# A macaron block on eight cores: the first mixture of experts with a token-major plain second layer, weight splits on VectorE, a joint state space and norms in one operation

## The diff under test

In the first mixture alone the second layer becomes plain float32 and token-major for every expert (the hidden block is the stationary factor, the weights move), so each result is scaled by a per-token gate and added to x directly; all biases of the second layer come in one small matmul. The hidden features are kept unsplit in a buffer for all experts. The first layer of experts 0 and 1 is plain. VectorE makes the first-layer weights' high and low parts (`first_split`) and the second-layer low parts, ScalarE the second-layer high ones; GpSimd's splits and adds are gone. In the second mixture VectorE does the adds. The matmuls that prepare the state space move into the first mixture. In the state space, pairs of per-tile operations become one of 256 columns. Each norm subtracts the mean and scales in one operation.

```diff
+PLAIN_FIRST = (0, 1)
+FIRST_SPLITS = [2, 3, 4, 5, 6, 7, 8, 0, 1]
+SECOND_SPLITS = list(range(1, LAST))
...
         def _(pool):
-            def low_of(k):
-                layer, q = SPLITS[k]
-                wait_high(pool, k)
-                pool.tensor_tensor(wt(w_lo, layer, q), wt(w_raw, layer, q), wt(w_hi, layer, q).bitcast(F32),
-                                   ALU.subtract).then_inc(lo_split, 1)
...
-            mixture(0)
+            setup()
             state_space()
-            mixture(1)
+            setup_mixing()
...
         def _(act):
+            def mixture_first():
+                router(0)
                 for j in range(PAIRS):
+                    act.wait_ge(f_z, j + 1)
+                    hidden_of(j).then_inc(f_h, 1)
                     if j == 0:
+                        gate_tanh_logits(0)
+                    if j == DIFF_AT[0]:
+                        gate_tanh_diff(0)
+                    if j in HIGH_AT:
+                        second_high(HIGH_AT[j])
...
         def _(dve):
+            def normed(n, r):
                 for t in range(TILES):
                     dve.wait_ge(ln_stats, TILES * n + t + 1)
-                    dve.tensor_scalar(tile(xc, t), tile(x, t), mv[:, t, 0:1], None, ALU.subtract).then_inc(ln_xc, 1)
...
+                    dve.tensor_scalar(tile(xh, t), tile(x, t), mv[:, t, 0:1], r[:, t:t + 1], ALU.subtract, ALU.mult)\
+                        .then_inc(ln_xh, 1)
...
+            def first_split(k):
+                q = FIRST_SPLITS[k]
+                wait_first(dve, q)
+                dve.tensor_copy(wt(w_hi, 1, q), raw(1, q)).then_inc(w1_hi_made, 1)
+                dve.wait_ge(w1_hi_made, k + 1)
+                dve.tensor_tensor(wt(w_lo, 1, q), raw(1, q), wt(w_hi, 1, q).bitcast(F32), ALU.subtract)\
+                    .then_inc(w1_split, 1)
+            def take(q):
+                dve.wait_ge(f_y, q + 1)
+                for t in range(TILES):
+                    if q:
+                        dve.wait_ge(f_added, f_adds(q) - TILES + t + 1)
+                    dve.scalar_tensor_tensor(tile(x, t), tile(y[q % Y_BANKS], t), half_gates[:, t, q:q + 1], tile(x, t),
+                                             ALU.mult, ALU.add).then_inc(f_added if q < LAST else x_done, 1)
...
+            def mixture_first():
+                norm(LN_MIX[0])
+                dve.wait_ge(early_loaded, 16)
+                turned_split(0)
+                gate_logits(0)
+                gate_top(0)
+                first_split(0)
+                gate_softmax(0)
+                first_split(1)
+                gate_weights(0)
+                dve.wait_ge(gate_half, 1)
+                take(0)
+                first_split(2)
+                take(1)
+                first_split(3)
+                gate_rows(0)
+                take(2)
+                second_low(0)
+                first_split(4)
+                take(3)
+                take_bias()
+                second_low(1)
+                first_split(5)
+                take(4)
...
+                second_low(4)
+                first_split(8)
+                take(7)
+                second_low(5)
+                second_low(6)
+                take(8)
...
         def _(pe):
+            def mixture_first():
+                turn(LN_MIX[0], (xh_T_act, xh_T_dve))
+                router(0)
+                def first(j):
+                    if j >= Z_BANKS:
+                        pe.wait_ge(f_h, j + 1 - Z_BANKS)
+                    q = j // 2
+                    if q in PLAIN_FIRST:
+                        if j % 2 == 0:
+                            wait_first(pe, q)
...
+                        plain_first(j).then_inc(f_z, 1)
+                    else:
+                        pe.wait_ge(w1_split, FIRST_SPLITS.index(q) + 1)
+                        split_first(j).then_inc(f_z, 1)
+                def second(q):
...
+                    pe.wait_ge(f_h, 2 * q + 2)
+                    if q >= Y_BANKS:
+                        pe.wait_ge(f_added, f_adds(q - Y_BANKS) + TILES)
+                    for t in range(TILES):
+                        for i in range(IT):
+                            last = pe.matmul(tile(y[q % Y_BANKS], t), h_of(q, i, t * P, (t + 1) * P), raw(2, q, i),
+                                             start=i == 0, stop=i == IT - 1)
+                    last.then_inc(f_y, 1)
...
                 for j in range(PAIRS):
                     if j + LOOKAHEAD < PAIRS:
+                        first(j + LOOKAHEAD)
...
+                    if j == SETUP_AT:
+                        pe.wait_ge(f_added, TILES * (BIAS_BEHIND + 2))
+                        setup()
+                    if j % 2:
+                        second(j // 2)
...
-WARM = {"a": 14, "r": 18, "l": 18, "c": 11, "h": 12, "m": 18, "router": 1, "start": 8}
+WARM = {"a": 8, "r": 18, "l": 18, "c": 11, "h": 12, "m": 18, "start": 8}
```

More of the change, by code:

```diff
@@ L39, with is_split @@
 W_BC_PARTS = ((0, E // 2), (E // 2, E - 1))
-POOL_ADDS = LAST - 2
-H_BUFS = 4
 SPLIT_BUFS = 3
[L47 to L60, removed]
+PLAIN_FIRST = (0, 1)
+FIRST_SPLITS = [2, 3, 4, 5, 6, 7, 8, 0, 1]
+SECOND_SPLITS = list(range(1, LAST))
+def is_split(j):
+    return j // 2 in SECOND_SPLITS
+HI_ON_SCALAR = {j for j in range(PAIRS) if is_split(j) and j % 2}
 EARLY = {}
@@ L132, in macaron_kernel, with h_of, h_pair @@
         eps_col, eps2_col = sb("eps_col", [P, 1]), sb("eps2_col", [P, 1])
-        xc, xh = sb("xc", [P, TOK]), sb("xh", [P, TOK])
+        xh = sb("xh", [P, TOK])
         xT, xT_hi, xT_lo = sb("xT", [P, TOK]), sb("xT_hi", [P, TOK], F32R), sb("xT_lo", [P, TOK], F32R)
-        h = [sb(f"h{n}", [P, 2 * TOK]) for n in range(H_BUFS)]
+        hidden = sb("hidden", [P, Q, IT * TOK])
+        def h_of(q, i, lo=0, hi=TOK):
+            return hidden[:, q, i * TOK + lo:i * TOK + hi]
+        def h_pair(j):
+            return hidden[:, j // 2, (j % 2) * 2 * TOK:(j % 2 + 1) * 2 * TOK]
         h_hi = [sb(f"h_hi{n}", [P, 2 * TOK], F32R) for n in range(SPLIT_BUFS)]
@@ L140, in macaron_kernel @@
         acc = sb("acc", [P, TOK])
-        weighted = [sb(f"weighted{n}", [P, TOK]) for n in range(E - 1)]
+        weighted = [sb(f"weighted{n}", [P, TOK]) for n in range(2)]
         w_bc = sb("w_bc", [P, E - 1, TOK])
@@ L170, in macaron_kernel @@
         xT_pad = sb("xT_pad", [P, TOK + 1])
-        r_relu, r_sq, r_gate, r_t = (sb(n, [P, TOK]) for n in ("r_relu", "r_sq", "r_gate", "r_t"))
+        r_relu, r_sq, r_gate, r_t = (h_of(0, i) for i in range(IT))
         ones, nhalf = sb("ones", [P, P]), sb("nhalf", [P, S])
@@ L233, in macaron_kernel, with wait_first, f_adds, splits_before @@
         stored = sem("stored")
[L235 to L274, removed]
+        def wait_first(eng, q):
+            eng.wait_ge(w1_first_loaded if q == 0 else w_loaded[q], 16)
+        def f_adds(q):
+            return TILES * (q + (q > BIAS_BEHIND))
+        split_pairs = [j for j in range(PAIRS) if is_split(j)]
+        def splits_before(j):
+            return sum(p < j for p in split_pairs)
+        def split_buffer(j):
+            return split_pairs.index(j) % SPLIT_BUFS
+        def buffer_freed(eng, j):
+            n = split_pairs.index(j) - SPLIT_BUFS
+            if n >= 0:
+                eng.wait_ge(y_step, split_pairs[n] + 1)
         block = ctx.enter_context(nc.Block())
@@ L288, in _ @@
                     sp.dma_start(side[:, :], side_in).then_inc(side_loaded, 16)
[L289 to L296, removed]
+            sp.wait_ge(wT_read, 2)
+            sp.dma_start(w_rows[:, :], wT[1:Q, :]).then_inc(w_stored, 16)
+            sp.wait_ge(w_stored, 16)
+            for n, (e0, e1) in enumerate(W_BC_PARTS):
+                rows = w_rows[e0:e1, :].unsqueeze(0).to_broadcast([P, e1 - e0, TOK])
+                sp.dma_start(w_bc[:, e0:e1, :], rows).then_inc(w_bc_loaded[n], 16)
             for t in range(TILES):
@@ L379, in deviation_then_tables, with router @@
                 act.preload_act_table_set(tables)
[L381 to L404, removed]
-                layer, q = SPLITS[k]
-                act.wait_ge(w_loaded[q], 16)
-                act.activation(wt(w_hi, layer, q), wt(w_raw, layer, q), ACT.Copy).then_inc(hi_split, 1)
-            def mixture(f):
-                if f == 0:
-                    high_of(0)
+            def router(f):
                 for t in range(TILES):
@@ L416, in mixture, with gate_tanh_logits, gate_tanh_diff, hidden_of @@
                 act.activation(r1[0:RH, :], SA[0:RH, 0:TOK], ACT.Relu, bias=ep("br1", RH)).then_inc(router_relu, 1)
+            def gate_tanh_logits(f):
+                act.wait_ge(logits_read, f + 1)
+                act.activation(th[:, :, :], lg[:, :, :], ACT.Tanh, scale=0.5).then_inc(gate_tanh, 1)
+            def gate_tanh_diff(f):
+                act.wait_ge(gate_diff, f + 1)
+                act.activation(th_diff[:, :], diff[:, :], ACT.Tanh, scale=0.25).then_inc(gate_tanh, 1)
+            def hidden_of(j):
```

(150 more changed lines are left out.)

419 lines of the change are left out of this document (179 added, 240 removed).

## What the kernel has to compute

```python
x = x + 0.5 * mixture(layernorm(x))      # x: (8, 256, 128)
x = x + state_space(layernorm(x), gamma, beta, ...)
x = x + 0.5 * mixture(layernorm(x))      # the same weights again
x = x + 0.5 * channel_mix(layernorm(x))
x = x + splat_attention(layernorm(x))
x = x + 0.5 * channel_mix(layernorm(x))

def mixture(x):                          # I = 512, E = 8 experts, K = 2
    gates = softmax(relu(x @ Wr1 + br1) @ Wr2 + br2)
    tg, ti = top_k(gates, 2);  tg = softmax(tg / 2)
    out = silu(x @ Ws1 + bs1) @ Ws2 + bs2
    for e in range(8):
        h = silu(x @ We1[e] + be1[e]) @ We2[e] + be2[e]
        out = out + sum(tg * (ti == e))[:, None] * h
    return out

def state_space(xn, ...):                # xn already normed once; it is normed again
    xb, z = split(norm(xn) @ W_in);  x_act = silu(conv3(xb) + conv_b)
    delta = softplus(x_act @ W_xp @ W_dt + b_dt)
    h = scan(exp(delta * A), delta * (x_act @ W_Bg @ W_Bp) * x_act)
    y = (x_act @ W_Cg @ W_Cp) * h + x_act * D_skip
    return (y * silu(z)) @ W_out + xn
```

## Baseline

| what | value |
|---|---|
| time, median of 3 runs | 119.58 us (118.53, 119.58, 121.55) |
| profiled execution: span of the slowest core (2) | 118.6 us |
| spans of the other cores | 114.5 to 117.8 us |
| busy share: TensorE / VectorE / ScalarE / GpSimd | 85% / 74% / 59% / 34% |
| chain that ended last: TensorE / VectorE / ScalarE | 55% / 25% / 6% |
| the first layer's first product; the logits reach VectorE | 10.06 us; 12.63 us |

### Its profile

How to read it: one execution, slowest core, us unless ns; L and a number is a source line. 1 busy time by engine, 2 the same in 40 slices (tenths; PEclk the granted TensorE clock), 3 DMA queues, 4 the chain that set the end, 5 groups by cost and what they waited for, 6 DMA issues and landing times.

```text
span 118.6 us, 2095 instructions; the slowest of 8 cores (114.5 to 118.6 us)
## 1 busy us (share of the span) xinstructions
PE 101.1 (85%) x701; PEld 93.9 (79%) x701; DVE 87.3 (74%) x258; ACT 70.2 (59%) x150; POOL 40.9 (34%) x50
## 2 busy tenths in 40 slices
PE   6929999816993499979799989999999999998990
PEld 6816999706992499969689859999999998986880
DVE  4625698999899999587237846988879849574851
ACT  4532659940597028823399468677777765597540
POOL 1008757991189353960059300000026720000000
PEclk9999999996799959997699999999999999999999
DMA  4799999700161000000000000000800000000001
GB/s 87 160 312 311 301 311 345 267 3 0 46 197 78 0 0 0 6 0 0 0 0 6 0 0 3 0 0 3 303 12 0 3 8 0 0 0 0 0 0 47
DMA packets 2635, 8.32 MB, mean 70 GB/s; under 512 B 304, under 2 KB 832, under 8 KB 2496
## 3 DMA queue, kind: packets, MB, share of 16 engines
q1 hardware_dynamic: 2624, 8.19, 22.5%
HBM read 8.04 MB, written 0.15 MB: 69 GB/s over the span
## 4 chain that ended last, share of the span: by engine, by line
PE 55%; DVE 25%; ACT 6%; DMA 5%; issue 5%; SPq 1%; DVEq 0%; ACTq 0%
PE z L835 6%; PE z L841 6%; PE z L838 6%; DMA w_raw<-w 5%; PE y L835 4%; PE z L827 4%; DVE h_lo L619 4%; PE y L838 4%; PE y L841 4%; DVE h_hi L617 3%; PE y L874 2%; PE y L904 1%; PE SA L920 1%; DVE acc L655 1%; PE SF L925 1%
## 5 line engine op out<-in xcount | busy, mean ns | idle before, releaser
L393 ACT ACTIVATE h<-z,early_params 128x256 f32<-128x256 f32 x72 | 29.9, 471 | 19.1 <-PE z L841 18.8
L313 POOL TENSOR_TENSOR w_lo<-w_raw,w_hi 128x512 fp32r<-128x512 f32 x16 | 21.7, 1368 | 16.8 <-ACT w_hi L407 16.3
L619 DVE TENSOR_TENSOR h_lo<-h,h_hi 128x512 fp32r<-128x512 f32 x28 | 25.1, 897 | 1.8 <-ACT h_hi L402 1.0
L835 PE MATMUL z<-xT_hi,w_hi 128*128 128x256 f32 x72 | 23.3, 323 | 0.0
L841 PE MATMUL z<-xT_hi,w_lo 128*128 128x256 f32 x72 | 21.9, 305 | 0.0
L838 PE MATMUL z<-xT_lo,w_hi 128*128 128x256 f32 x72 | 21.9, 305 | 0.0
L307 POOL TENSOR_TENSOR acc<-acc,weighted 128x256 f32<-128x256 f32 x12 | 11.0, 918 | 29.0 <-DVE weighted L638 28.0
L835 PEld LDWEIGHTS z<-xT_hi,w_hi 128*128 128x128 f32 x72 | 15.2, 211 | 1.4 <-issue 1.2
L838 PEld LDWEIGHTS z<-xT_lo,w_hi 128*128 128x128 f32 x72 | 15.4, 214 | 0.1
L841 PEld LDWEIGHTS z<-xT_hi,w_lo 128*128 128x128 f32 x72 | 15.4, 214 | 0.0
L835 PE MATMUL y<-h_hi,w_hi 128*128 128x256 f32 x40 | 12.3, 308 | 2.1 <-DVE h_lo L619 2.1
(11 more groups left out here) (228 smaller groups left out, 200.2 us busy)
## 6 DMA issues: line engine op xcount, KB each, us to landing
w_raw<-w SPq DMA_DIRECT2D x9, 512.0 KB, 10.9
side_params<-side SPq DMA_DIRECT2D x1, 1221.0 KB, 15.7
w_bc<-w_rows SPq DMA_DIRECT2D x2, 512.0 KB, 4.8
w_bc<-w_rows SPq DMA_DIRECT2D x2, 384.0 KB, 5.3
x_res<-x SPq DMA_DIRECT2D x1, 128.0 KB, 2.5
out<-x_res SPq DMA_DIRECT2D x2, 64.0 KB, 2.0
early_params<-early SPq DMA_DIRECT2D x1, 107.0 KB, 3.0
w_rows<-wT SPq DMA_DIRECT2D x2, 8.0 KB
```

The lines of the kernel that those rows point to most:

```text
L313: pool.tensor_tensor(wt(w_lo, layer, q), wt(w_raw, layer, q), wt(w_hi, layer, q).bitcast(F32), ALU.subtract).then_inc(lo_split, 1)
L393: last = act.activation(h[n % H_BUFS][:, n2 * TOK:(n2 + 1) * TOK], z[n % Z_BANKS][:, n2 * TOK:(n2 + 1) * TOK], ACT.Silu, bias=bias1(q, i + ...
L619: dve.tensor_tensor(h_lo[buf][:, :], h[n % H_BUFS][:, :], h_hi[buf][:, :].bitcast(F32), ALU.subtract)\
L835: pe.matmul(dst, hi, m_hi, start=start, stop=False)
```

## Measured

Change in run time: -8.2%.

| | before | after |
|---|---|---|
| time, median | 119.81 us (118.53 to 121.55, 4 runs) | 109.82 us (109.78 to 110.29, 4 runs) |
| ratio | | 0.918, 95% interval 0.912 to 0.924 |
| profiled execution: span of its slowest core | 118.6 us | 108.2 us (its time 110.29 us) |
| busy: TensorE / VectorE / GpSimd | 101.1 / 87.3 / 40.9 us | 99.9 / 71.0 / 8.1 us |
| x complete after the first mixture | 53.84 us | 44.32 us |

"x complete" is the start of the next norm's statistics on the slowest core. The kernel is 8.2% faster. Of 10.4 us of span, 9.5 us were won in the first mixture and 0.8 us in the state space; from there to the end the two traces run 51.7 and 51.6 us.

The account below looks back on a forecast made before the run. VectorE was taken to hold the first mixture before, TensorE to be the longer one after. Span 118.6 - 8 - 2 - 0.5 = 108.1 us, some 0.9 us more as a median: 109.0 us, range 104.0 to 113.0.

Parts of the forecast that it names:

- Step 1: First mixture, VectorE: splits 10.4 us, low halves 5.0, accumulations 7.0, gates 5; from 12.6 us, done at 40 us at the earliest.
- Step 2: First mixture, TensorE: products rise from 26.5 to 29.8 us; started at 10 us, mixture ends near 46 instead of 54 us.
- Step 3: Behind the first mixture: setup matmuls (1.47 us) and six of 14 clock-keeping matmuls leave the path, 2 us less.
- Step 4: State space and norms: joint state-space operations and shorter norms give 0.5 us together.
- Step 5: Second mixture: stays bound by TensorE with the same passes, adds fit into VectorE's slack, no change.

## Review

### Why the prediction was right, and where its terms were off

**The main cause.** The kernel gained 10 us (119.81 to 109.82 us, ratio 0.918, interval 0.912 to 0.924) because VectorE no longer holds the first mixture. It was overloaded in two ways: by 14 splits of hidden features, and by GpSimd, whose 16 subtractions beside it stretched its operations (the low half of the hidden features 1072 ns for 690 to 721; a 16-element product 1217 ns for 175). Two more lines of VectorE in the kernel before, 8 to 54 us:

```profile
L574 DVE TENSOR_TENSOR ex<-ex_num,ex_rden 128x16 f32<-128x16 f32 x1 | 1.2, 1217 | 0.0
L655 DVE TENSOR_TENSOR acc<-acc,weighted 128x256 f32<-128x256 f32 x1 | 1.6, 1552 | 0.0
```

The runs on that follow. The row of the change as it is goes with the 119.8 us of before above, all other rows with kernels before of their own, which took 118.8 us on either of two chips:

| hidden features of the first mixture | low halves of the weights | time | ratio to before |
|---|---|---|---|
| split (before) | GpSimd | 118.8 us | 1 |
| split | GpSimd, read by nobody | 118.8 us | 1.002 |
| split | none, high halves read instead | 108.0 us | 0.917 |
| plain | GpSimd | 111.9 us | 0.944 |
| plain (the change) | VectorE | 109.8 us | 0.918 |
| plain | VectorE, and 16 unread subtractions on GpSimd | 123.0 us | 1.043 |

Taking GpSimd's subtractions away, with the hidden splits kept, is worth 10.8 us by itself (118.8 to 108.0 us, in a kernel that multiplies by the high halves again and so computes another value), and their results were never waited for at a cost. Plain hidden features are what makes room for the subtractions on VectorE (10.9 us of its time); with the other parts of the change they bring 6.9 us even with the subtractions on GpSimd. The two do not add up, as either takes VectorE out of the way, and TensorE comes next: in the kernel after its chain has no gap from 8.02 to 41.98 us.

GpSimd's adds cost something too, on the cores that set the time. The second line above is one addition of VectorE that took 1552 ns on the slowest core and on the second slowest, and 425 ns on the six others. From the logits to x complete these two took 41.2 and 40.9 us, the six 39.4 to 39.8 us. In the kernel after all eight cores take 32.9 to 33.6 us.

**A rival: TensorE's clock.** Before, the granted clock fell to 0.5 (1.2 GHz) on every core at least once in the first mixture, after the change on none. It is not what makes the mixture long: from 18 us to x complete the mean was 0.90 on six cores and 0.95 on two, yet a core with 0.90 took 39.39 us from the logits on and one with 0.95 took 39.41 us. What the falls that all eight cores share cost was not separated.

The Trainium skill, "SBUF — State Buffer", section "Who interferes with whom", says that a VectorE instruction with two SBUF inputs contends with a GpSimd instruction that reads SBUF, that a copy, cast or `tensor_scalar` can too, and that one of the two is then blocked for the other's whole instruction. The traces agree: the unread subtractions of 1.31 us made a 16-element `tensor_scalar` last 1.25 us. In the run with plain hidden features and the low halves on GpSimd, the sums that read y from PSUM took at most 351 ns, also those at 33.7 us, inside two of GpSimd's subtractions.

**Step 1, VectorE's load in the mixture: right.** I summed it with uncontended rows: 438 ns for a high half, 721 ns for a subtraction, 350 ns for an accumulation. Measured: 420 ns, 692 and 682 ns, 346 ns. I put its end at 40 us at the earliest and judged TensorE the longer one. It was: VectorE waited 7.1 us for y.

**Step 2, TensorE's load: the work right, its start and one term off.** I added 29.8 us of products, 2.5 us of small matmuls and 3.5 us for the clock and waits, 35.8 us in all; from the first product to the last the trace has 8.0 to 43.8 us, 35.8 us. The nine second layers took 1.79 us each, 16.1 us, as forecast; the plain first layer took 6.3 us instead of 3.6 us, as its matmuls ran at half their later pace until about 14 us, and that used up most of the allowance. But I let it start at 10 us, as before, where ScalarE made the first high half, behind a transfer that landed at 7.99 us, ahead of the copies that the router needs. After the change nothing stands ahead of those copies and the first product needs no split. So the mixture ended at 44.3 us and not at 46 us: 9.5 us won, not 8. The same reordering in the kernel before, tried alone, did not shorten the time (ratio 1.007, interval 1.000 to 1.013), though in the profiled execution x was complete 0.7 to 1.5 us earlier on three cores whose logits came 1.2 to 2.0 us earlier than on four others. Why the time keeps nothing of it is not shown; the slowest core was one with the colliding addition. In the kernel after a head start counts in full: on the core whose logits come first, at 8.31 us, x is complete at 41.16 us, on the last, at 11.01 us, at 44.32 us.

**Step 3, what lies between mixture and state space, 2 us less: the number right, by luck.** I let the setup matmuls (1.47 us) and six of 14 clock-keeping ones go, and priced those by 2.88 us for 14. From x complete to the norm's first transpose it took 3.77 us on the slowest core before and 1.66 us after, 2.1 us less. But the 14 took 2.88 us because TensorE had fallen to its low clock there; the kernel before in that stretch and in the next (stretch, length, busy us, granted clock):

```profile
53.90:57.80 3.90, 3.90 (x21) 3.78 (x22) 1.72 (x11) 0.99 (x3) 0.00 (x0) 0.63 0.00 0
57.80:67.00 9.20, 8.37 (x60) 7.28 (x59) 5.43 (x20) 7.37 (x14) 5.94 (x10) 0.97 0.01 2
```

That holds for the two slowest cores alone, those with the colliding addition. The six others kept 1.00 and took 2.59 us, so what the change takes away at full clock is 0.9 us.

**Step 4, joint operations and shorter norms, 0.5 us less: wrong, it came out 1.2 us more.** From that transpose to the end of the state space it took 9.33 us before (9.13 us from 57.81 us on, where the chain passes to the transposes) and 10.66 us after, 1.3 us more; the rest of the kernel gave 0.1 us. What I left out is the clock. Six clock-keeping matmuls and the setup matmuls had kept TensorE busy there; now it stood idle for 1.3 us before the transpose and again for 0.7 us behind it, and the granted clock in the state space was 0.84 as a mean, with 0.5 (1.2 GHz) in the convolution. With 18 clock-keeping matmuls instead of 8 the clock stayed at 1.00 (2.4 GHz) and the same stretch took 9.25 us. The fairest comparison is at full clock: from the padded norm to the end of the state space it took 8.7 us before on six cores, and 8.8 us on all eight with the joint operations and the 18 matmuls. So the joint operations gave nothing that can be seen. The new order has the 0.67 us product for the gate ahead of the convolution, and both halves of the padded norm one after the other on VectorE; whether these take back what the joint operations save was not tried.

So the low clock was not new but moved and spread. Before, two cores had it, in the norm's gap, and took 13.1 and 13.2 us from x complete to the end of the state space, against 11.7 us on the six others. After, seven cores had it, in the convolution, and took 12.1 to 12.5 us, against 10.9 us on the eighth. The eighth had the same idle time of 1.3 us: such a wait can cost the clock, it need not. The Trainium skill, "TensorE: Matmul & The Clock Gate", section "HAM oscillation — how this bites in real kernels", describes a kernel whose waits for transfers, some 3 to 5 us each, throw TensorE back to its low clock. Here waits of 1.3 and 0.7 us were enough on seven cores of eight.

The norms gave nothing either. Before, the subtraction of the mean ran while ScalarE made the deviation; the timeline of the second last norm (start us, us, engine, line, operation) shows it, first of the kernel before, then of the kernel after:

```profile
103.34 1.28 ACT L497 ACT_TABLE_LOAD   x1
...
103.89 0.48 DVE L513 BATCH_NORM_STATS2 stat<-x_res 128x6 f32<-128x128 f32 x2
104.29 0.30 DVE L516 BATCH_NORM_AGGREGATE mv<-stat 128x2 f32<-128x6 f32 x2
104.50 0.47 DVE L519 TENSOR_SCALAR xc<-x_res,mv 128x128 f32<-128x128 f32 x2
104.64 0.29 ACT L375 ACTIVATE sd<-mv,eps_col 128x2 f32<-128x2 f32 x1
```

```profile
93.73 0.48 DVE L487 BATCH_NORM_STATS2 stat<-x_res 128x6 f32<-128x128 f32 x2
94.13 0.30 DVE L490 BATCH_NORM_AGGREGATE mv<-stat 128x2 f32<-128x6 f32 x2
94.48 0.29 ACT L352 ACTIVATE sd<-mv,eps_col 128x2 f32<-128x2 f32 x1
94.81 0.17 DVE L500 RECIPROCAL rstd<-sd 128x2 f32<-128x2 f32 x1 [0.38 <-ACT sd L352]
```

From the statistics to the norm's first transpose it takes 1.62 us before (103.89 to 105.51) and 1.68 us after (93.73 to 95.41): an operation that ran while another engine was at work is free, and taking it out leaves idle time, 0.38 us here.

**Step 5, the second mixture unchanged: right.** From its norm to the end the kernels take 51.7 and 51.6 us, though VectorE does the adds.

The gain missed in the sum was 1.5 us in the mixture and 0.1 us behind it, the gain that did not come 1.7 us in the state space and the norms. They nearly cancel: 108.1 us of span was forecast and 108.2 us measured, closer than the terms deserved, and that is luck. From span to time I added 0.9 us; the kernel after takes 1.9 to 2.1 us more than its slowest core's span in each of its four executions, which is why the time missed by more (0.8 us) than the span did (0.1 us).

### What to carry to other kernels

Price work on GpSimd by what it does to VectorE's chain: count the VectorE operations between SBUF tiles that run beside it, and charge each dependent one, however small, up to one whole GpSimd operation (here 1.2 us for operations of 0.17 us). Look at the slowest cores first: one collision there can set the time of all. Work that is moved off GpSimd can be cheaper on a VectorE that is already 74% busy, if something else is taken from VectorE for it. When a stage in front of small matmuls is shortened, look at TensorE's idle time there and at the granted clock behind it core by core; idle time of another engine may be free, that of TensorE may be paid for later.

### What the runs showed of the hardware that was not expected

- A VectorE operation of two elements per partition lasts as long as one of 512 beside a busy GpSimd: half_gates (18 elements) 1.19 us, `diff` (2) 1.19 us, against 0.16 to 0.18 us alone. Reductions, `max` and reciprocals on the same tiles were not stretched (0.17, 0.16 and 0.25 us, while GpSimd was busy).
- Seven of eight cores lost the clock behind idle times of 1.3 and 0.7 us of TensorE, one with the same idle time did not, in the same execution of the same program; it costs 1.2 to 1.6 us where it happens. Ten more clock-keeping matmuls in the first of the two idle times kept it on all eight.
- The granted clock has a value between its two levels too: 0.81, for 6.7 to 15.2 us of the first mixture on all eight cores, in the run with plain hidden features and the low halves on GpSimd, and in no other trace here. What brings it was not tried.
- In the kernel after, until about 14 us, the entries of the plain first layer start 0.43 us apart, and from there on 0.22 us apart, as in the second mixture; in the kernel before the split passes take 0.21 us instead of 0.12 us until about 16.5 us. The profile records a clock of 1.00 there, though this is the pace that other stretches have at 0.5. Whether the clock was low was not tried.
